# Layer 0 bias add on POOL, one slot ahead of the residual add that reads it

**Profile.** The page is one execution under the profiler, slowest core; times in us unless marked ns, Lnnn a source line. Parts: engine busy times, 40 slices in busy tenths (PEclk is TensorE's granted clock), DMA queues, the critical chain, the costliest instruction groups (busy, mean ns, idle before and its releaser), DMA issues. The chain is left out here.

```text
span 3545.2 us, 47208 instructions
## 1 busy us (share of the span) xinstructions
PE 3180.9 (90%) x17096; PEld 2239.1 (63%) x17096; DVE 2235.6 (63%) x3916; ACT 1393.1 (39%) x2999; POOL 1363.7 (38%) x1357
## 2 busy tenths in 40 slices
PE   8789888885399999999999999999999968999998
PEld 7645545553277667766766676667666636777776
DVE  2176777773486568656865776577657736666643
ACT  1155566664232223222222222222223227666663
POOL 0036788787154335423533453245324501111110
PEclk9889899997699999999999999999999979999999
DMA  4422222221312122222221222222212253445422
GB/s 122 133 72 76 85 84 91 91 75 58 115 63 88 60 70 68 88 63 70 69 88 55 79 69 79 63 76 72 78 55 78 66 157 115 156 127 168 148 84 94
DMA packets 197495, 314.41 MB, mean 89 GB/s; under 512 B 69504, under 2 KB 69760, under 8 KB 196752
## 3 DMA queue, kind: packets, MB, share of 16 engines
q1 hardware_dynamic: 191712, 310.58, 28.0%
q10 hardware_dynamic: 5552, 0.82, 0.2%
HBM read 233.00 MB, written 78.32 MB: 88 GB/s over the span
## 5 line engine op out<-in xcount | busy, mean ns | idle before, releaser
L91 PE MATMUL mb_ps<-mb_yh,mb_wih 128*128 128x512 f32 x1216 | 517.0, 425 | 8.9 <-ACT mb_g L934 3.8
L93 PE MATMUL mb_ps<-mb_yh,mb_wil 128*128 128x512 f32 x1216 | 483.4, 398 | 0.0
L92 PE MATMUL mb_ps<-mb_yl,mb_wih 128*128 128x512 f32 x1216 | 481.0, 396 | 0.0
L996 DVE SCALAR_TENSOR_TENSOR mb_cv<-mb_ps,mb_cw,mb_cv 128x511 f32<-128x511 f32 (+2 forms) x480 | 359.1, 748 | 180.5 <-ACT mb_cv L949 124.0
L882 PE MATMUL mb_ps<-mb_wo,mb_u 128*128 128x512 f32 x1024 | 453.3, 596 | 3.2 <-POOL mb_u L1161 3.2
L1149 POOL TENSOR_TENSOR mb_xw<-mb_xp,mb_lm 128x192 f32<-128x192 f32 x256 | 131.3, 513 | 827.2 <-DVE mb_xp L1078 827.2
L882 PEld LDWEIGHTS mb_ps<-mb_wo,mb_u 128*128 128x128 f32 x1024 | 193.9, 191 | 224.2 <-issue 216.7
L1153 POOL TENSOR_TENSOR mb_gm<-mb_lm,mb_g 128x512 f32<-128x512 f32 x256 | 328.8, 1284 | 0.0
L1073 DVE TENSOR_TENSOR_SCAN mb_lm<-mb_de,mb_ps 128x512 f32<-128x512 f32 x256 | 298.5, 1206 | 3.4 <-POOL mb_xw L1149 3.4
L1593 POOL TENSOR_TENSOR l_sc<-l_sc,l_rs 128x616 f32<-128x616 f32 x64 | 78.0, 1218 | 516.3 <-DVE l_rs L1571 516.3
L91 PEld LDWEIGHTS mb_ps<-mb_yh,mb_wih 128*128 128x128 f32 x1216 | 230.1, 189 | 73.2 <-DVE mb_cv L996 11.1
(11 more groups left out here) (213 smaller groups left out, 6570.2 us busy)
## 6 DMA issues: line engine op xcount, KB each, us to landing
mb_de<-scratch_decay SPq DMA_DIRECT2D x128, 512.0 KB
mb_pb<-scratch_prefix SPq DMA_DIRECT2D x256, 128.0 KB, 3.0
l_x_in<-in_xT SPq DMA_DIRECT2D x64, 256.0 KB, 2.7
l_xb<-in_x SPq DMA_DIRECT2D x64, 256.0 KB, 3.1
scratch_y<-l_y SPq DMA_DIRECT2D x64, 256.0 KB, 3.4
mb_y<-scratch_y SPq DMA_DIRECT2D x64, 256.0 KB, 4.2
scratch_o<-mb_o SPq DMA_DIRECT2D x64, 256.0 KB, 2.3
l_o_in<-scratch_o SPq DMA_DIRECT2D x64, 256.0 KB, 5.7
```

The lines of the kernel that those rows point to most:

```text
L91: e.matmul(out, w[0], x[0], start=start, stop=False)
L92: e.matmul(out, w[0], x[1], start=False, stop=False)
L93: return e.matmul(out, w[1], x[0], start=False, stop=stop)
L996: e.scalar_tensor_tensor(out=cv[:, ring, n:S], in0=ps[:, bank, 0:S - n], scalar=cw[:, j, k:k + 1], in1=cv[:, ring, n:S], op0=ALU.mult, op1 ...
```

**Starting point.**

- median of 3 runs: 3540.58 us (3539.0 to 3543.86)
- profiled execution: 3547.0 us, span 3545.2 us
- PE busy: 3180.9 us, 90%
- DVE busy: 2235.6 us, 63%
- ACT busy: 1393.1 us, 39%
- POOL busy: 1363.7 us, 38%
- first and last residual add of layer 0 (L466, 64 of them): 239.6 and 861.1 us
- granted TensorE clock, mean: 0.951

**Computes.**

```python
context = context.transpose(0, 2, 1, 3).reshape(B, Qlen, D)
out = context @ Wo + bo
resid = query + out
mu = jnp.mean(resid, axis=-1, keepdims=True)
var = jnp.mean(jnp.square(resid - mu), axis=-1, keepdims=True)
return (resid - mu) * jax.lax.rsqrt(var + LN_EPS) * gamma + beta
```

**Change tried.** The bias add keeps its place in POOL's order within a slot. It acts on the row of x of unit t-6 where it acted on that of unit t-7. The residual add on DVE still takes unit t-7. The loads of x, their buffers (four) and all waits are as they were.

```diff
                 if KT + t < SLOTS:
                     split_x(KT + t)
-                if 0 <= t - PROJECT < SLOTS:
-                    i = t - PROJECT
+                if 0 <= t - PROJECT + 1 < SLOTS:
+                    i = t - PROJECT + 1
                     w.wait_ge(x_loaded[i % XR], i // XR)
                     w.wait_ge(bo_loaded)
                     e.tensor_tensor(xb[:, i % XR, :], xb[:, i % XR, :], bo[:], ALU.add).then_inc(x_biased.sem, 1)
```

**Effect.** Change in run time: -2.3%.

The changed kernel takes 3462.52 us (median; 3459.94 to 3465.23), the kernel before 3542.22 us: a ratio of 0.9771, with a 95% interval of 0.975 to 0.9792, so 80 us or 2.3% less. The span of the profiled execution is 3462.3 us, against 3545.2.

A forecast was written before the change was run, and what follows sets the result against it. A loop through POOL's bias add was taken to bound layer 0's slots at 10.17 us; 1.25 us less in some 52 slots takes off 65 us, giving 3476 us, with 3461 to 3501 us 8 times in 10.

The forecast's parts named there:

- The cause: Layer 0's steady slots: a loop through POOL, whose bias add delays DVE's residual add, sets 10.17 us a slot.
- The profile's "issue": DVE's 2.47 us idle before the residual add, filed under "issue", was said to end with POOL's bias add.
- TensorE becomes the limit: Layer 0 after the change: PE sets the slot, 8.65 us early in the layer, so not all idling comes back.
- The gain per slot: Layer 0 slots: 1.25 us less each, out of at most 1.52.
- the bound of 1.52: Most a layer 0 slot can gain: 10.17 - 8.65 = 1.52 us.
- POOL's lag: POOL lags in slots with the norm's small refinement steps, so 1.25 us a slot was taken, not 1.52.
- The clock: PE, waiting in new places, might be granted a lower clock, giving 3548 us; named only within the rival.
- The drain: Layer 0 after the last query: no gain counted; only slots up to the end of the queries were.
- The sum: Some 52 slots between the norm's start and the queries' end: 65 us off, later stages unchanged.
- The rival: POOL's later steps keep 10.17 us slots: about 3540 us, or 3548; chance within 0.2% 0.04, slower 0.02.

**Why the prediction was right, and which of its terms were too small.**

- **The cause was read rightly.** A launch went from 3542.22 to 3462.52 us. The prediction said that a wait sets layer 0's slot: VectorE's residual add waits for POOL's bias add, POOL's bias add comes behind the norm's steps, these hang on the query, and the query comes behind the weighing that VectorE has made late. The main cause of the 80 us is that this wait is gone: the residual add had idled 130.6 us for it, TensorE in turn 69.5 us for the divided context, and 8.2 us of the latter are left. With the bias add one unit ahead as in the changed kernel, but VectorE made to wait for the bias add of the same slot all the same, the kernel took 3544.77 us, the time before (3540.66 us, measured beside it). With the bias add of the same unit only moved up ahead of the gamma product it took 3457.72 us, about as fast as the change (ratios of 0.9761 and 0.9771 to the kernel before, with intervals that overlap).
- **The profile's "issue" was a semaphore wait.** The step from "the bias add ended at 562.41 us, the residual add began at 562.51" to "the one released the other" held: with the wait put back, the idle times of 2.46 and 1.24 us came back. This is what the page "Perfetto Trace Analysis" of the Trainium skill asks for under Optimization Strategy: to look for what blocks an engine's gaps, and to "determine how to make those dependencies start sooner, or complete faster". Here the gap to be explained was on VectorE, though TensorE was the engine to be filled.
- **TensorE becomes the limit, as said.** With the bias add left out altogether a slot took 8.68 us, and TensorE was busy in 448.96 of 451 us; the changed kernel stands at 8.85 us, and the kernel before stood at 10.18.
- **The gain per slot was put a little small.** It was put at 1.25 us, which leaves 0.27 of the bound of 1.52 for POOL's lag. Measured at full clock it is 1.33 (10.18 - 8.85), 4 us more over 52 slots, and what is left above the slot without a bias add is 0.17 (8.85 - 8.68). The lag is there, and where it was expected: the division waits for the low half of the context 11 times, 15.5 us in all, the 1.41 us case directly behind the norm's small steps.
- **The clock was left out of the sum.** It was named only as a danger. In the kernel before, the granted clock was 0.90 from 300 to 400 us and 0.95 from 400 to 500, and 16 slots took 173.6 us (287.13 to 460.74), 10.7 more than 16 slots of 10.18. In the changed kernel the clock was 1.00 there and 16 slots took 142.4 us (284.80 to 427.21), 1 us above 16 of 8.85. TensorE did not idle more in those 173.6 us (busy in 154.17 of them, 89%) than from 500 to 600 us at full clock (86%), so the extra time is work at a lower clock. So about 10 us came back with the clock in this pair of profiled executions. Of the kernels run, both with the wait show the dips (0.90 and 0.94 from 300 to 400 us), and none of the three without it does. Their size varies: with the wait put back the same 16 slots took 168.2 us (287.25 to 455.48), 5 above 16 of 10.18.
- **The drain was put at zero.** After the last query, the six remaining units took 39.3 us before and 32.4 us after, 7 us less. The residual add's idle time there was 23.7 us before (3.18 + 3.13 + 5.46 + 4.62 + 4.09 + 3.21) and 14.0 us after (4.04 + 3.75 + 2.20 + 4.00).
- **The sum.** 65 us were forecast; the 52 slots gave 75.6 us in the trace (534.66 less 459.02), the drain 6.9 and the slots ahead of them 2.3. (The 75.6 are a little under 52 times 1.33 and the clock's 10, mainly since the last four of these slots, in which the x split has already ended, differed by only 0.73 us each.) That makes 84.8 us at the last residual add, of which the whole span keeps 82.9; the medians lie 79.7 apart. The measured 3462.52 us lie inside the range of 3461 to 3501 us but close to its low end, and it is mainly the clock and the drain that put it there.
- **The rival did not come about.** POOL's later steps were to keep the slot at 10.17 us, perhaps at a lower clock. They had the time to follow: POOL still idles 48.7 us ahead of gamma, and the granted clock was 1.00 from 300 to 600 us.

**What to carry to other kernels.**

In a software pipeline, ask of every small operation what stands ahead of it in its engine's program: a 1.3 us add that depends on a load alone cost some 80 us because it stood behind work that hung on the same slot's matmuls, and so closed a loop between engines. Take such an operation a unit ahead, or put it where its engine already waits. To size the gain, look for a stretch of the same loop in which the wait does not exist yet (here 8.66 us a slot, before the norm's work began), and add what the drain and, where the profile shows a lowered clock, the stalled stretches give back.

**What the runs showed of the hardware.**

**Behind a wait of 3 us TensorE ran at half its clock.** The kernel before, in stretches of 4 us (us; busy us of TensorE, its weight loads, VectorE, ScalarE and POOL with counts; granted clock; DMA share and GB/s):

```profile
330.00:334.00 4.00, 3.40 (x15) 2.40 (x13) 3.90 (x6) 2.61 (x7) 2.54 (x3) 1.00 0.41 141
334.00:338.00 4.00, 1.55 (x8) 0.47 (x12) 3.74 (x3) 0.82 (x2) 4.00 (x3) 0.82 0.12 12
338.00:342.00 4.00, 4.00 (x21) 0.70 (x13) 1.56 (x4) 3.60 (x6) 2.89 (x6) 0.50 0.81 246
342.00:346.00 4.00, 4.00 (x15) 3.22 (x16) 3.87 (x4) 0.82 (x2) 0.00 (x0) 0.83 0.06 22
```

The weighing (L339, L341) and the score (L319) in that stretch:

```profile
336.45 1.90 PE L339 MATMUL l_ps<-l_pt,l_v 77*32 77x512 f32 x8 [3.04 <-DVE l_cn L482]
338.05 2.01 PE L341 MATMUL l_ps<-l_pt,l_ones 77*32 77x512 f32 x8
339.99 2.00 PE L319 MATMUL l_ps<-l_qt,l_kt 32*77 32x512 f32 x8
```

TensorE waited 3.04 us for the divided context, up to 336.45 us; the granted clock then stood at 0.50, which is 1.2 GHz, from 338 to 342 us. The weighing and the score, about 1.1 us each at full clock, ran 1.90, 2.01 and 2.00 us. From 500 to 700 us the same kernel waited 1.4 us a slot and kept 1.00, so it was the longer waits that went with the dips. No run changed the length of these waits alone, so that they cause the dips is not shown. The Trainium skill, "TensorE: Matmul & The Clock Gate", What's actually happening, ties the level to "how busy the PE has been recently"; the trace agrees: 0.50 behind the stretch in which TensorE was busy 1.55 of 4 us.

**POOL and VectorE stretch each other, and the extra time moves with the phase.** POOL's groups from 300 to 700 us (line, count, busy us, mean ns, idle before), the kernel before and then the changed one:

```profile
L528 POOL TENSOR_TENSOR l_xl<-l_x_in,l_xh 128x512 fp32r<-128x512 f32 x38 | 77.2, 2031 | 0.0
L556 POOL TENSOR_TENSOR l_y<-l_y,l_beta 128x512 f32<-128x512 f32 x39 | 61.8, 1584 | 3.1
...
L554 POOL TENSOR_TENSOR l_y<-l_y,l_gamma 128x512 f32<-128x512 f32 x39 | 51.2, 1313 | 65.6 <-ACT l_y L390 65.6
```

```profile
L556 POOL TENSOR_TENSOR l_y<-l_y,l_beta 128x512 f32<-128x512 f32 x46 | 88.0, 1912 | 3.6
L554 POOL TENSOR_TENSOR l_y<-l_y,l_gamma 128x512 f32<-128x512 f32 x46 | 74.8, 1627 | 27.1 <-ACT l_y L390 27.1
L528 POOL TENSOR_TENSOR l_xl<-l_x_in,l_xh 128x512 fp32r<-128x512 f32 x45 | 59.9, 1332 | 0.0
```

The x split fell from 2.03 to 1.33 us with nothing changed in it, while beta rose by 0.33 and gamma by 0.31 us. In the kernel before the split (558.92 to 561.17 us) ran beside VectorE's clip (from 558.47, 1.57 us long); in the changed one the clip (522.00 to 524.07) falls beside beta (from 523.06), which takes 2.13 us. VectorE is stretched too: the clip took 1.57 us in every slot before from 460 to 700 us, and from 1.21 to 2.07 us in the changed kernel. The three steps of POOL together went from 4.93 to 4.87 us, so a faster POOL is not where the gain of 1.33 us a slot came from. The page "GPSIMD Engine Reference" of the Trainium skill, Specifications, says that POOL's interfaces to SBUF are shared with VectorE, and the trace agrees: the x split takes 1.3 us away from the clip and 2.3 us beside it. No run took the clip away, so that link rests on the overlap in time.
